# The leaky step of the last two masked items, on VectorE instead of ScalarE

**Trace summary.** One profiled execution on the slowest core, in us unless ns is written; L12 is line 12 of the kernel. 1 busy time (PEld: TensorE's weight loads), 2 busy tenths in 40 slices (PEclk: granted clock), 3 DMA queues, 4 the chain that ended last, 5 costly groups with the idle time before them and its releaser, 6 DMA issues. The chain is left out here.

```text
span 142.2 us, 4279 instructions; the slowest of 8 cores (138.6 to 142.2 us)
## 1 busy us (share of the span) xinstructions
PE 126.4 (89%) x1692; PEld 107.3 (75%) x1692; DVE 82.3 (58%) x173; ACT 89.7 (63%) x211; POOL 84.8 (60%) x100
## 2 busy tenths in 40 slices
PE   6369989999999999799996999799999999897882
PEld 2079979889969878599884997589887877774750
DVE  0052641717777286664378653976278367869873
ACT  3064529387029919796976886668735926698870
POOL 1023568979965896569861588657940894592200
PEclk9999999999689999999999999999999999999999
DMA  4999994000000000000000000000000000000034
GB/s 90 216 305 299 324 323 168 5 0 5 0 0 7 2 7 0 0 0 5 0 5 0 0 5 0 5 2 0 5 5 0 0 7 0 0 5 0 34 116 148
DMA packets 2275, 7.43 MB, mean 52 GB/s; under 512 B 208, under 2 KB 1232, under 8 KB 2000
## 3 DMA queue, kind: packets, MB, share of 16 engines
q1 hardware_dynamic: 2256, 7.17, 16.4%
HBM read 6.12 MB, written 1.05 MB: 50 GB/s over the span
## 5 line engine op out<-in xcount | busy, mean ns | idle before, releaser
L1372 POOL TENSOR_TENSOR E<-E,edge 128x512 f32<-128x512 f32 x32 | 40.5, 1283 | 14.8 <-ACT E L799 14.6
L1078 DVE TENSOR_REDUCE SC<-SC 128x16 f32<-128x2048 f32 x8 | 18.4, 2299 | 8.0 <-PE SC L367 8.0
L238 PE MATMUL B<-w_hi,XH 128*128 128x258 f32 (+1 forms) x64 | 19.2, 300 | 0.1
L239 PE MATMUL B<-w_lo,XH 128*128 128x258 f32 (+1 forms) x64 | 18.1, 283 | 0.0
L240 PE MATMUL B<-w_hi,XL 128*128 128x258 f32 (+1 forms) x64 | 18.0, 282 | 0.0
L1345 POOL TENSOR_TENSOR w_lo<-raw,w_hi 128x512 fp32r<-128x512 f32 x7 | 8.3, 1185 | 12.6 <-ACT w_hi L738 12.6
L254 PE MATMUL B<-XH,w_hi 128*128 128x256 f32 x64 | 12.1, 315 | 3.7 <-ACT w_hi L738 3.4
L254 PEld LDWEIGHTS B<-XH,w_hi 128*128 128x128 f32 x64 | 9.4, 206 | 5.3 <-ACT XH L747 4.3
L238 PEld LDWEIGHTS B<-w_hi,XH 128*128 128x128 f32 x64 | 12.1, 189 | 1.3 <-issue 0.7
L799 ACT ACTIVATE E<-SC,node 128x512 f32<-128x512 f32 x16 | 10.8, 693 | 3.0 <-PE SC L395 2.9
L239 PEld LDWEIGHTS B<-w_lo,XH 128*128 128x128 f32 x64 | 12.2, 190 | 0.0
(11 more groups left out here) (119 smaller groups left out, 311.8 us busy)
## 6 DMA issues: line engine op xcount, KB each, us to landing
raw<-in_raw SPq DMA_DIRECT2D x2, 1024.0 KB, 17.1
raw<-in_raw SPq DMA_DIRECT2D x2, 512.0 KB, 13.8
raw<-in_raw SPq DMA_DIRECT2D x1, 896.0 KB, 12.0
raw<-in_raw SPq DMA_DIRECT2D x1, 768.0 KB, 17.8
out<-raw SPq DMA_DIRECT2D x3, 256.0 KB, 2.2
raw<-in_raw SPq DMA_DIRECT2D x1, 640.0 KB, 9.2
raw<-in_raw SPq DMA_DIRECT2D x1, 597.5 KB, 6.2
out<-raw SPq DMA_DIRECT2D x2, 128.0 KB, 1.8
```

Of the source, the lines that this page charges most:

```text
L238: nc.tensor.matmul(o, l_hi, r_hi, start=start, stop=False)
L239: nc.tensor.matmul(o, l_hi, r_lo, start=False, stop=False)
L1078: nc.vector.tensor_reduce(SC[:, 0, 0:R4 * JM].rearrange("p (r c) -> p r c", c=JM), SC[:, :, :].rearrange("p r (c n) -> p r c n", c=JM), AX ...
L1372: nc.gpsimd.tensor_tensor(e, e, edge[:, f, g, :].unsqueeze(1).broadcast_to([P, 2 * KT, N]), ALU.mult)\
```

**Starting point.**

| what | before |
|---|---|
| measured time, median of 3 runs | 143.2 us (142.73 to 143.38) |
| profiled execution, its own time | 143.94 us |
| its span, slowest core (core 3) | 142.2 us |
| spans of the 8 cores | 138.6 to 142.2 us |
| TensorE matmul busy | 126.4 us (89%) |
| VectorE busy | 82.3 us (58%) |
| ScalarE busy | 89.7 us (63%) |
| GpSimd busy | 84.8 us (60%) |

**Computes.**

```python
feat_proj = jnp.einsum('bnd,de->bne', feats, W_fc) + b_fc
q = jnp.einsum('bnd,do->bno', feat_proj, w_q) + b_q
k = jnp.einsum('bnd,do->bno', feat_proj, w_k) + b_k
logits = q + jnp.swapaxes(k, 2, 1)
masked = logits + (1.0 - adj_mat) * NEG_BIG
masked = jnp.where(masked >= 0, masked, LEAKY_SLOPE * masked)   # the leaky step
atten = jax.nn.softmax(masked, axis=-1)
out = jnp.einsum('bnm,bmd->bnd', atten, feat_proj)
return out + feats
```

**Change tried.** The leaky step of items 6 and 7 is computed by VectorE as max(0.01 x, x) in one operation, directly ahead of the maximum in VectorE's list, and a semaphore of its own counts it. The three calls in ScalarE's list that did this are gone. Before it writes into its buffer, the step waits for the exponentials of the item two before.

```diff
@@ -37,6 +37,7 @@
 
 B_Q, B_K, B_FC, B_V0, B_O0, B_GAMMA, B_BETA, B_V2 = (0, 1), (2, 3), (4, 5), 6, 7, 8, 9, 10
 N_BCOL = 11
+LATE_LEAKY = 6
 C_EYE = 0
 C_BCOL = C_EYE + P
 C_QKW = C_BCOL + N_BCOL * KT
@@ -202,6 +203,7 @@
 
         mv_ready, vx_done, sp_ready = sem("mv_ready"), sem("vx_done"), sem("sp_ready")
         logit_done, leaky_done, mmax_done = sem("logit_done"), sem("leaky_done"), sem("mmax_done")
+        late_leaky_done = sem("late_leaky_done")
         mexp_done, mrec_done, norm_done = sem("mexp_done"), sem("mrec_done"), sem("norm_done")
         pt_ready, pt_done, mo_ready = sem("pt_ready"), sem("pt_done"), sem("mo_ready")
         x2t_done, fin_done = sem("x2t_done"), sem("fin_done")
@@ -1008,16 +1010,13 @@
             act_seeds(act, 7, (1,))
             act_high_x3(act, 3, (0,))
             act_masked_exps(act, 5, BOTH)
-            act_masked_leaky(act, 6, BOTH)
             act_masked_probs(act, 5, BOTH, 1)
             act_high_x3(act, 3, (1,))
             act_masked_values(act, 7, (0,), 2)
             act_masked_exps(act, 6, BOTH)
-            act_masked_leaky(act, 7, (0,))
             act_masked_values(act, 7, (1,), 2)
             act_masked_probs(act, 6, BOTH, 3)
             act_masked_exps(act, 7, (0,))
-            act_masked_leaky(act, 7, (1,))
             act_masked_exps(act, 7, (1,))
             act_masked_probs(act, 7, (0,), 0)
             act_masked_probs(act, 7, (1,), 3)
@@ -1168,8 +1167,18 @@
                 nc.vector.scalar_tensor_tensor(logit[:, m % 2, j, :], B[:, b, j * N:(j + 1) * N], VX[:, m % 3, j, D + 1:DX],
                                                mask_bias[:, 2 * pair + j, :], ALU.add, ALU.add).then_inc(logit_done, 1)
 
+        def dve_masked_leaky(dve, m, js):
+            dve.wait_ge(logit_done, upto(m, js))
+            dve.wait_ge(mexp_done, 2 * (m - 1))
+            b, part = m % 2, slice(js[0], js[-1] + 1)
+            nc.vector.scalar_tensor_tensor(leaky[:, b, part, :], logit[:, b, part, :], LEAKY, logit[:, b, part, :],
+                                           ALU.mult, ALU.max).then_inc(late_leaky_done, len(js))
+
         def dve_masked_max(dve, m, js):
-            dve.wait_ge(leaky_done, upto(m, js))
+            if m < LATE_LEAKY:
+                dve.wait_ge(leaky_done, upto(m, js))
+            else:
+                dve.wait_ge(late_leaky_done, upto(m - LATE_LEAKY, js))
             b, part = m % 2, slice(js[0], js[-1] + 1)
             nc.vector.tensor_reduce(nmax1[:, b, part], leaky[:, b, part, :], AX.X, ALU.max, negate=True)\
                 .then_inc(mmax_done, len(js))
@@ -1308,13 +1317,16 @@
             dve_masked_reciprocal(dve, 5, BOTH)
             dve_add_out(dve, 7, (1,), 0)
             dve_masked_finish(dve, 4, BOTH, 3)
+            dve_masked_leaky(dve, 6, BOTH)
             dve_masked_max(dve, 6, BOTH)
             dve_masked_logits(dve, 7, (0,), 1)
             dve_masked_finish(dve, 5, BOTH, 0)
             dve_masked_reciprocal(dve, 6, BOTH)
+            dve_masked_leaky(dve, 7, (0,))
             dve_masked_max(dve, 7, (0,))
             dve_masked_logits(dve, 7, (1,), 0)
             dve_masked_reciprocal(dve, 7, (0,))
+            dve_masked_leaky(dve, 7, (1,))
             dve_masked_max(dve, 7, (1,))
             dve_rows_back(dve, 7, 1)
             dve_masked_finish(dve, 6, BOTH, 2)
```

**Outcome.** Change in run time: +0.5%.

| what | before | after |
|---|---|---|
| median, 10 runs each | 143.21 us (142.73 to 143.94) | 144.03 us (143.70 to 144.94) |
| ratio after / before | | 1.005 (95% interval 1.0028 to 1.0073) |
| profiled execution, its own time | 143.94 us | 144.03 us |
| its span, slowest core | 142.2 us (core 3) | 142.2 us (core 1) |
| spans of the 8 cores | 138.6 to 142.2 us | 139.0 to 142.2 us |

What follows compares the result with a forecast made beforehand. The prediction took hand-overs between ScalarE and VectorE to bound the last ten microseconds, hardly TensorE. Its terms, +0.13 to +0.2 us and another +0.1 us, were summed to about +0.2 us on 143.2: 143.4 us, range 142.9 to 143.9.

Steps and rivals of the forecast that it cites:

- no change beyond 0.5%: Whole kernel: a time of about 143.4 us, within 0.5% of the 143.2 us before; chance 0.76.
- +0.13 to +0.2 us: Net delay after item 6's later exponentials (0.42 to 0.5 us) and 0.29 us returned on ScalarE by item 7's first half.
- another +0.1 us: Item 7's second half: reciprocal plus leaky step on VectorE, 0.51 us, against 0.41 us freed on ScalarE.
- Taking item 6's step from ScalarE gives nothing back there: At item 6's maximum: it waited for VectorE finishing item 4, not for ScalarE, so no time returns on ScalarE.
- The step costs 0.42 us: Item 6's leaky step on VectorE, priced from a 128x256 operation; the maximum's wait adds up to about 0.1 us.
- ScalarE gets 0.29 us of its time back: Item 7's first-half leaky step leaves ScalarE's chain ahead of the last value copy, returning 0.29 us.
- the premise that TensorE's own work hardly bounds anything there: Last ten microseconds: small operations hand over between ScalarE and VectorE, and TensorE's own work hardly bounds; no size given.
- Item 7's second half adds another 0.1 us: Ahead of the last maximum: the step on VectorE follows the first half's reciprocal, 0.51 us against 0.41 us on ScalarE.
- Slower if the delays add with no credit: Strongest way to slower: delays of three places, 0.5 + 0.2 + 0.2 us, add up to 144.1 us; slower had chance 0.12.

Runs made afterwards that it cites:

- the run where nothing was late: Against the changed kernel, item 6's leaky step goes back to ScalarE and both halves of item 7 stay on VectorE; 143.45 us against 143.34 us, ratio 1.000.

**Why the prediction was wrong.**

The prediction was 143.4 us, range 142.9 to 143.9, no change beyond 0.5% the likeliest; measured were 144.03 us and a ratio of 1.005 (1.0028 to 1.0073). It foresaw a small delay and where it begins, but the size was wrong: +0.2 us foreseen, against +0.59 us in the traces. The +0.59 us is measured on a stretch that all cores share, from the start of item 7's last output addition on VectorE to the start of the last pair of finishes (6.56 us before, 7.15 us after), called the stretch below. The prediction's own terms, +0.13 to +0.2 us and another +0.1 us, add up to +0.23 to +0.3 us, and it gave +0.2 us.

The main cause: the leaky step of item 6, 128x256 elements with both operands in SBUF, was put on VectorE where GpSimd is reading SBUF for its last subtraction, directly ahead of the maximum that the tail of the kernel hangs on. It took 0.74 us there, and the maximum came 0.85 us later. With only item 6's step back on ScalarE the kernel took 143.45 us, against 143.34 us of the kernel before, measured again beside it (ratio 1.000); with item 6's step as the only one on VectorE it took 144.35 us (1.0061).

Point by point:

- *Taking item 6's step from ScalarE gives nothing back there, and on VectorE it stands between the finish of item 4 and the maximum.* Right: that finish is followed by the leaky step at once, and the maximum waits for it.
- *The step costs 0.42 us, as a 128x256 operation of the same kind, and up to 0.1 us for the maximum's wait on it.* This is the step that failed. The 0.42 us was read from an operation with one operand in PSUM. The wait of the maximum was right: 133.14 + 0.74 = 133.88, maximum at 133.99, 0.11 us. But the operation took 0.74 us, as it overlapped a GpSimd subtraction that ended at 133.60 us. With that subtraction cut from 256 to 16 elements in a row the step took 0.41 us and the kernel 143.57 us (1.0012); with the step one place earlier, where GpSimd is idle, it took 0.42 us and the kernel 143.55 us (1.0014). So the price was right for the operation and wrong for the place, by 0.32 us, which the end of the stretch shows in full. The Trainium skill, page "SBUF — State Buffer", section "Who interferes with whom", states this as a rule: a VectorE instruction with two SBUF inputs contends with a GpSimd instruction that reads SBUF, over an exclusive lock, so that whichever issues second blocks until the first has finished. The traces here agree that the second is held: 0.74 us beside GpSimd and 0.41 to 0.42 us without it. The loss of 0.32 us is smaller than the 0.46 us that GpSimd had left when the step began. That it is GpSimd's reading of SBUF, and not some other part of its operation, is the page's statement; no run here separates the two.
- *ScalarE gets 0.29 us of its time back before its last copy to VX (the value copy of item 7's second half), which leaves +0.13 to +0.2 us.* Wrong too, and with it the premise that TensorE's own work hardly bounds anything there. The copy did start sooner for it: 0.48 us late, against 0.78 us late with item 7's steps left on ScalarE. But the delay reaches the end through TensorE, whose list has item 6's transposes and four more ahead of the last spread, that of the last graph's key column. That spread came 0.73 us late after a maximum 0.85 us late, against 0.75 us with item 7's steps left on ScalarE. With the step one place earlier the copy was not late at all, and the spread was still 0.20 us late. With item 7 alone on VectorE the copy started no sooner, as it waited 0.28 us for TensorE's projection, and the stretch fell by 0.03 us.
- *Item 7's second half adds another 0.1 us, since its step on VectorE stands behind a reciprocal.* Wrong in sign here: from the start of the last logits to the start of the last maximum it was 0.81 us before (0.35 logits, 0.40 ScalarE step and hand-overs) and 0.71 us after. The last logits were by then later than the exponential that the reciprocal waits for, so the reciprocal was hidden. In the run where nothing was late the reciprocal did hold the step, and the gain was only 0.03 us.
- *Slower if the delays add with no credit, 144.1 us.* The forecast named that outcome with a chance of 0.12, and the measured 144.03 us comes near it, partly by luck: it is not three delays, but one of 0.85 us that lost little on its way, and there was a credit.

The small total would have come out about right at the foreseen price, and that in part by luck. With GpSimd's subtraction cut short the step cost 0.41 us, the maximum came 0.52 us late and the end of the stretch 0.27 us late, within the +0.23 to +0.3 us that the terms give. But the delay ran through TensorE and not through ScalarE's copy, and the credit came mostly from the last half, where a further cost was foreseen.

What remains open: the stretch explains 0.59 us of a measured 0.7 to 0.8 us. The rest lies within the interval of the ratio. The variants miss their stretch by about as much and on both sides, by their ratios 0.87 us against 0.75 us with item 6 alone on VectorE and 0.17 us against 0.27 us with GpSimd cut short, so it may be noise; no run shows it.

**What to carry to other kernels.**

Before an operation with two operands in SBUF is moved to VectorE, look at what GpSimd does at that moment: price it from a row with the same kinds of operands, not only the same size, and add up to what is left of the overlapping GpSimd operation (here 0.46 us were left and 0.32 us were lost). One place earlier or later in the list can be worth more than the operation's own time; here it turned +0.59 us into +0.07 us. And follow a delay through the in-order list of every engine that consumes the result, for time freed on an engine that then waits for the delayed result is no credit.

**What the runs showed of the hardware.**

- VectorE beside GpSimd, both operands in SBUF: 128x256 took 0.74 us, ending 0.28 us after GpSimd's subtraction; 0.41 to 0.42 us otherwise. The GpSimd operation kept its 0.64 us in both kernels: the one that came second paid.
- Beside the same kind of GpSimd subtraction, VectorE operations with one large operand in PSUM kept their time: the pair of finishes took 0.87 us with and without the overlap. So did a single operation that began while GpSimd was already at work: in the kernel before, a 128x512 one with an operand in PSUM took 0.69 us at 75.04 us, with GpSimd in a multiplication of SBUF tiles from 74.87 to 75.48 us, and 0.69 us at 43.50 us, where GpSimd was idle until 44.15 us.
- A maximum that reads the output of the operation just ahead of it on VectorE started 0.11 us after that operation's end with 256 elements and 0.03 to 0.04 us after it with 128. I did not look for the cause.
